# Second attention of a two-layer block: k is projected first in every tile, k's blocks are copied a tile earlier, the transpose of v is written scattered, the transpose of the probabilities moves into the next tile

**Profile.** How to read it: one execution, slowest core, us unless ns; L and a number is a source line. 1 busy time by engine, 2 the same in 40 slices (tenths; PEclk the granted TensorE clock), 3 DMA queues, 4 the chain that set the end, 5 groups by cost and what they waited for, 6 DMA issues and landing times.

```text
span 600.3 us, 9302 instructions
## 1 busy us (share of the span) xinstructions
PE 555.1 (92%) x3700; PEld 432.1 (72%) x3700; DVE 317.9 (53%) x474; ACT 247.8 (41%) x378; POOL 334.6 (56%) x318
## 2 busy tenths in 40 slices
PE   7877999999999999999999987989788789999996
PEld 5543454788888888888888866767667668888884
DVE  1898626563464543230016595777777554444066
ACT  0865776232222222220000019999999843333000
POOL 8793001007897576676598690445454349977611
PEclk9987999999999999999999997998998899999999
DMA  8321000003544432111122130000000003322112
GB/s 262 134 77 47 1 3 1 1 2 119 196 140 169 147 109 82 39 54 53 54 87 72 35 106 19 19 20 19 20 20 21 1 6 100 94 82 71 54 52 87
DMA packets 22924, 40.10 MB, mean 67 GB/s; under 512 B 2144, under 2 KB 4576, under 8 KB 22880
## 3 DMA queue, kind: packets, MB, share of 16 engines
q1 hardware_dynamic: 18368, 30.44, 16.3%
q10 hardware_dynamic: 4512, 9.04, 4.5%
HBM read 37.38 MB, written 2.10 MB: 66 GB/s over the span
## 4 chain that ended last, share of the span: by engine, by line
PE 68%; DVE 10%; ACT 9%; issue 9%; POOL 1%; DMA 1%; SPq 0%; POOLq 0%; DVEq 0%; ACTq 0%
PE banks L474 20%; PE banks L476 19%; PE banks L478 15%; ACT vbd L1000 5%; DVE smax L1103 4%; PE banks L567 3%; ACT kbd L987 2%; PE banks L552 2%; PE banks L708 2%; PE banks L526 1%; PE banks L602 1%; PE banks L611 1%; DMA b_qkv<-bqkv 1%; PE banks L725 1%; POOL rstd L348 1%
## 5 line engine op out<-in xcount | busy, mean ns | idle before, releaser
L474 PE MATMUL banks<-xh,ring 128*128 128x512 f32 x400 | 156.8, 392 | 0.8 <-DVE xl L1152 0.8
L476 PE MATMUL banks<-xl,ring 128*128 128x512 f32 x400 | 155.8, 390 | 1.6 <-issue 1.6
L463 POOL TENSOR_TENSOR ring<-raw,ring 128x512 fp32r<-128x512 f32 x75 | 100.5, 1340 | 5.9
L348 POOL TENSOR_TENSOR rstd<-mv,half 128x1 f32<-128x1 f32 x32 | 19.3, 604 | 146.2 <-DVE mv L1184 146.2
L476 PEld LDWEIGHTS banks<-xl,ring 128*128 128x128 f32 x400 | 75.1, 188 | 17.6 <-issue 2.2
L474 PEld LDWEIGHTS banks<-xh,ring 128*128 128x128 f32 x400 | 75.1, 188 | 17.1 <-DVE xl L1152 1.3
L478 PE MATMUL banks<-xh,ring 128*128 128x512 f32 x224 | 87.2, 389 | 0.0
L459 POOL TENSOR_TENSOR ring<-raw,uscale 128x512 fp32r<-128x512 f32 x42 | 44.8, 1066 | 57.1 <-PE banks L478 55.1
L915 ACT CAST hid<-hf 128x512 fp32r<-128x512 f32 x46 | 28.6, 621 | 109.3 <-DVE hf L1208 71.1
L474 PE MATMUL banks<-ring,hid 128*128 128x512 f32 x184 | 71.8, 390 | 0.0
L478 PE MATMUL banks<-ring,hid 128*128 128x512 f32 x184 | 71.6, 389 | 0.0
(11 more groups left out here) (138 smaller groups left out, 961.5 us busy)
## 6 DMA issues: line engine op xcount, KB each, us to landing
raw<-units SPq DMA_DIRECT2D x87, 256.0 KB, 2.6
scan<-units ACTq DMA_DIRECT2D x8, 1024.0 KB, 5.9
x_tok<-x SPq DMA_DIRECT2D x1, 2048.0 KB, 10.7
out<-x_tok SPq DMA_DIRECT2D x8, 256.0 KB, 2.0
xT<-xT SPq DMA_DIRECT2D x4, 256.0 KB, 5.7
xT<-xT SPq DMA_DIRECT2D x1, 1024.0 KB, 7.9
bias<-b SPq DMA_DIRECT2D x1, 768.0 KB, 4.2
w_qkv<-wqkv ACTq DMA_DIRECT2D x1, 384.0 KB, 3.2
```

Of the source, the lines that this page charges most:

```text
L348: nc.gpsimd.tensor_tensor(rstd[:, n % 2:n % 2 + 1], mv[:, n % 2, 1:2], half[:], ALU.pow)\
L463: nc.gpsimd.tensor_tensor(lo, w, hi.bitcast(F32), ALU.subtract).then_inc(w_ready, 1)
L474: nc.tensor.matmul(psum, sh, mh, start=first, stop=False)
L476: mm = nc.tensor.matmul(psum, sh, ml, start=False, stop=last and sl is None)
```

**Old kernel.**

| what | value |
|---|---|
| time, median of three runs | 599.44 us |
| the profiled execution's own time | 602.05 us |
| its span in the trace | 600.3 us |
| TensorE / VectorE / ScalarE / GpSimd busy over the span | 92% / 53% / 41% / 56% |
| from 428.0 to 442.0 us: TensorE, VectorE, ScalarE, GpSimd busy | 11.57, 10.88, 13.68, 7.12 us |
| from 346.0 to 489.0 us: the same | 117.97, 102.95, 119.57, 65.67 us |
| ScalarE, one tile: exponential, cast of x, copy of v | 1.06, 0.59, 0.59 us |
| ScalarE: copy from SBUF of 128x512 (the hidden product, L915) | 0.62 us |
| VectorE, evacuation of k | 0.68 us |
| first `kbd` copy starts; kT of tile 0 starts | 359.79; 357.83 us |
| last copy of v out of PSUM (tile 7) starts | 459.59 us |
| VectorE's transpose of the last tile's context starts | 477.82 us |
| last `xl` of the attention starts; TensorE's product that needs it starts | 488.44; 489.18 us |

**Computes.**

```python
def _L1_attn_ref(hidden_states, wq, bq, wk, bk, wv, bv, wl, bl):
    B, S, E = hidden_states.shape          # 2, 512, 512
    H, D = (32, 16)
    q = (hidden_states @ wq.T + bq).reshape(B, S, H, D)
    k = (hidden_states @ wk.T + bk).reshape(B, S, H, D)
    v = (hidden_states @ wv.T + bv).reshape(B, S, H, D)
    scores = jnp.einsum('bshd,bstd->bsht', q, k) / np.sqrt(D).astype(np.float32)
    probs = jax.nn.softmax(scores, axis=-1)
    context = jnp.einsum('bsht,bstd->bshd', probs, v).reshape(B, S, E)
    return context
...
x = _layernorm(x + _L1_attn_ref(x, ...), axis=-1)
x = _layernorm(x + _L1_ffn_ref(x, ...), axis=-1)   # gate, up, silu, down
```

**Change tried.** In every tile TensorE projects k before q, and VectorE evacuates and transposes k before q. ScalarE copies k's blocks of tile s within its tile s (before: in s + 1), behind block 0 of v of tile s - 1; v's blocks are spread between other work. The buffer `vT` is [32, 16] per partition where it was [16, 32], so VectorE's transpose of v writes scattered and ScalarE's copies read runs of 16. VectorE transposes the probabilities of tile s - 2 at the start of its tile s. After tile 7 the order changes on every engine: the scores of tile 7 and the context of tile 6 come ahead of the first gate product, the context of tile 7 behind the second; GpSimd makes blocks 2 and 3 of the last tile's v; in GpSimd's loop the bias of v comes ahead of the inverse deviation.

```diff
             bias_v = sb("bias_v", [P, E1, H1], F32, s2)
-            vT = sb("vT", [P, E1, 32], F32, s2)
+            vT = sb("vT", [P, 32, E1], F32, s2)
             pr = sb("pr", [P, 32, 32], F32, s2)
...
 
+            def last_value_blocks():
+
+                pool.wait_ge(dve_vT, TILES)
+                pool.wait_ge(pe_C1, TILES - 1)
+                for j in (2, 3):
+                    to = vbd[32 * j:32 * j + 32].rearrange("p (s g) i e -> p s g i e", g=4)
+                    for g in range(4):
+                        ins = nc.gpsimd.tensor_copy(to[:, :, g, j, 0:E1],
+                                                    vT[32 * g:32 * g + 32].rearrange("p (s i) e -> p s i e", i=4)[:, :, j, :])
+                        if (j, g) != (3, 3):
+                            step(ins)
+                ins.then_inc(pool_vbd, 1)
+                pool.wait_ge(pool_vbd, 1)
+
             ms(zeros[:].bitcast(F32), 0.0).then_inc(pool_zeros, 1)
...
                                                bias1[:, 2, :].rearrange("p (h e) -> p h e", h=H1)))
-                if U_GU1 + 3 <= u <= U_GU1 + TILES:
-                    shift_context(u - U_GU1 - 3)
                 if U_GU1 < u <= U_GU1 + TILES:
                     add_value_bias(u - U_GU1 - 1)
+                if U_GU1 + 3 <= u < U_GU1 + TILES:
+                    shift_context(u - U_GU1 - 3)
                 if u == U_GU1 + TILES:
+                    last_value_blocks()
+                    shift_context(5)
                     add_context(6)
+                    add_context(7)
                     shift_context(6)
-                    add_context(7)
                     shift_context(7)
...
                     pe.wait_ge(dve_ke, TILES)
+                    pe.wait_ge(dve_qe, TILES)
                 if k == 1 and layer == 1:
...
                 done, free = ((pe_q1, dve_qe), (pe_k1, dve_ke), (pe_v1, act_ve))[i]
-                if t == 0 and i == 0:
+                if t == 0 and i == 1:
                     pe.wait_ge(w_ready, U_GU1)
                     pe.wait_ge(dve_xl, TILES + 3)
-                if i == 0:
+                if i == 1:
                     pe.wait_ge(dve_xl, TILES + t + 1)
...
                 pe.wait_ge(dve_prT, t + 1)
-                pe.wait_ge(act_vbd, 4 * (t + 1))
+                pe.wait_ge(act_vbd, 4 * (t + 1) if t < 7 else 4 * t + 2)
+                if t == 7:
+                    pe.wait_ge(pool_vbd, 1)
                 if t == 0:
...
             for s in range(TILES):
-                project1(s, 0)
+                project1(s, 1)
                 if s >= 2:
                     context1(s - 2)
                 if s >= 1:
                     scores1(s - 1)
                 if s >= 3:
                     transpose_x(2, s - 3, 3)
-                project1(s, 1)
+                project1(s, 0)
                 project1(s, 2)
                 if s == 0:
                     transpose_x(1, 6, 6)
                     transpose_x(1, 7, 7)
+            scores1(7)
+            context1(6)
 
             def feed_forward1(w_lo):
                 gate_up(1, 0, w_lo)
-                context1(6)
-                scores1(7)
                 gate_up(1, 1, w_lo)
                 transpose_x(2, 5, 4)
                 context1(7)
+                gate_up(1, 2, w_lo)
                 transpose_x(2, 6, 5)
-                gate_up(1, 2, w_lo)
                 gate_up(1, 3, w_lo, lambda: transpose_x(2, 7, 6))
...
                         ins = nc.scalar.copy(to[:, :, g, j, 0:E1],
-                                             vT[32 * g:32 * g + 32].rearrange("p e (s i) -> p s e i", i=4)[:, :, :, j])
+                                             vT[32 * g:32 * g + 32].rearrange("p (s i) e -> p s i e", i=4)[:, :, j, :])
                 ins.then_inc(act_vbd, len(blocks))
...
             for s in range(TILES):
-                if s >= 1:
-                    k_blocks(s - 1)
                 if s >= 3:
                     normalise(s - 3)
                 if s >= 1:
-                    v_blocks(s - 1, (0, 1, 2))
+                    v_blocks(s - 1, (0,))
+                k_blocks(s)
+                if s >= 1:
+                    v_blocks(s - 1, (1,))
                 if s >= 3:
                     x_hi(2 * TILES + s - 3, 3)
                 if s >= 1:
+                    v_blocks(s - 1, (2,))
                     exp1(s - 1)
                     v_blocks(s - 1, (3,))
                 evacuate_v(s)
-            k_blocks(7)
+            v_blocks(7, (0,))
+            exp1(7)
+            v_blocks(7, (1,))
             normalise(5)
-            v_blocks(7, (0, 1, 2, 3))
-            exp1(7)
+            silu(1, 0)
+            x_hi(2 * TILES + 5, 4)
+            silu(1, 1)
+            hidden_hi(1, 0)
             normalise(6)
-            x_hi(2 * TILES + 5, 4)
-            silu(1, 0)
+            hidden_hi(1, 1)
             x_hi(2 * TILES + 6, 5)
-            hidden_hi(1, 0)
-            silu(1, 1)
-            hidden_hi(1, 1)
+            silu(1, 2)
             normalise(7)
-            silu(1, 2)
             hidden_hi(1, 2)
...
                     dve.wait_ge(act_vbd, 4 * t)
-                nc.vector.transpose(vT[:], vs[:]).then_inc(dve_vT, 1)
+                nc.vector.transpose(vT[:].rearrange("p i e -> p e i"), vs[:]).then_inc(dve_vT, 1)
 
...
             for s in range(TILES):
+                if s >= 2:
+                    turn_probs(s - 2)
                 if s >= 3:
                     moments(2 * TILES + s - 3)
                 if s >= 1:
                     turn_v(s - 1)
-                evacuate1(s, 0)
+                evacuate1(s, 1)
+                turn_k(s)
                 if s == 0:
                     x_lo(TILES + 6, 6)
                     x_lo(TILES + 7, 7)
                 if s >= 2:
                     turn_context(s - 2)
-                turn_q(s)
                 if s >= 1:
                     softmax1(s - 1)
                 if s >= 3:
                     x_lo(2 * TILES + s - 3, 3)
-                evacuate1(s, 1)
-                turn_k(s)
-                if s >= 1:
-                    turn_probs(s - 1)
+                evacuate1(s, 0)
+                turn_q(s)
+            turn_probs(6)
+            turn_v(7)
+            softmax1(7)
+            turn_context(6)
             moments(2 * TILES + 5)
-            turn_v(7)
-            turn_context(6)
-            softmax1(7)
+            turn_probs(7)
+            hidden_product(1, 0)
+            turn_context(7)
+            x_lo(2 * TILES + 5, 4)
+            hidden_product(1, 1)
+            hidden_lo(1, 0)
             moments(2 * TILES + 6)
-            turn_probs(7)
-            x_lo(2 * TILES + 5, 4)
-            turn_context(7)
-            hidden_product(1, 0)
-            x_lo(2 * TILES + 6, 5)
-            hidden_lo(1, 0)
-            hidden_product(1, 1)
             hidden_lo(1, 1)
             moments(2 * TILES + 7)
+            x_lo(2 * TILES + 6, 5)
             hidden(1, 2)
```

More of the change, by code:

```diff
@@ L195, in build @@
         pool_nmr = sem("pool_nmr")
+        pool_vbd = sem("pool_vbd")
         act_kbd = sem("act_kbd")
```

**Forecast.** ScalarE bound the old tile at 14.37 us; the new loop through ScalarE, GpSimd and VectorE was to take 15.65 us. With an earlier start and some 7 us won in the tail, about 4 us more: 603 us, range 595 to 613.

**Effect.** Run time went up by 2.8%.

The changed kernel takes 617.52 us, the median of four runs (614.34 to 618.41), against 599.47 us before: a ratio of 1.0282, 95% interval 1.0236 to 1.0328. It is slower by 18 us. The profiled execution after has a span of 616.3 us where the one before has 600.3 us, so 16.0 us of the loss can be read from the two traces. In the rows of after, the lines of the kernel have moved: the copy into `vbd` is L1020, the copy into `kbd` L1007, the transposes of k and v are L1334 and L1340, the bias of v is L374, v's copy out of PSUM L1030.

The account below looks back on a forecast made before the run.

Parts of the forecast that it names:

- its sum of the links: Second attention, from ScalarE's copy of v to the next tile's: the links sum to 15.65 us a tile, 1.3 more than before.
- The prices of the layout: Second attention: VectorE's transpose of v rises from 0.71 to about 1.15 us; ScalarE's copies fall from 0.428 to 0.31 us.
- the tail: Behind tile 7's v copy: no k blocks, half of v's blocks on GpSimd, scores and context earlier; some 7 us back.
- the prediction's moments: Tile 7's v copied at about 471 instead of 459.6 us; product needing the last tile at about 493 instead of 489.2.
- If the copies don't get cheaper: Case for ScalarE's copies of v's blocks: without the cheaper copies the kernel ends at about 612 us.
- A tile of about 13 us: Second attention, loop looser than counted: kernel ends at about 592 us; chance of faster by over 0.2%: 0.22.

**Why the prediction was right in direction and wrong in size.**

- **Main cause.** The change is slower because it closes a loop through four engines: ScalarE copies v out of PSUM, GpSimd adds its bias, VectorE transposes it and then evacuates and transposes the next tile's k, ScalarE copies k's blocks, and fourteen smaller operations later it copies the next v. A tile takes 15.52 us instead of 14.37, though in such a turn ScalarE is busy for only 11.95 us, TensorE for 11.8 and VectorE for 11.5. With ScalarE's copies of k's blocks put back to the start of the next tile, and nothing else, the busy times stay, a tile takes 13.04 us and the kernel 601.2 us instead of 617.5. This step of the prediction held: its sum of the links gave 15.65 us a tile, and tile 7's copy of v at about 471 us instead of 459.6, 11.4 us later; counted from the last work ahead of the second attention, it came 10.4 us later, of the 16.0 us between the two profiled executions.
- **The prices of the layout held.** ScalarE's copy of 128 elements read in runs of 16 takes 0.301 us (the prediction's estimate was 0.31), read with a stride 0.428; VectorE's transpose of v written scattered takes 1.10 us (the estimate was 1.15), in runs 0.71. The layout alone, in the old order, took the kernel to 594.9 us against 600.5. The Trainium skill, page "SBUF — State Buffer", section "Door 1: The DMA port swizzle", says that consecutive accesses within one 16-byte line run at full bandwidth and each step to a new line is penalised; the rows agree in direction, 0.127 us a copy for a stride of 128 bytes against runs of 64 bytes.
- **The step that failed is the tail.** The prediction said that the tail, the work behind tile 7's copy of v, "wins back some 7 us" and summed to 4 us more, where the kernel took 18 us more; measured from that copy to the last `xl` (the last tile's normalised output made ready for TensorE), the tail lost 2.9 us (31.7 instead of 28.9). That difference of 10 us is most of the miss. The sum had taken the move of the scores of tile 7 and the context of tile 6 ahead of the gate product for a gain and had no term for what it exposes: the runtime branch by which TensorE picks its code for the second feed-forward. In the old order the last semaphore wait ahead of the branch was that of tile 7's v product, and only 1.6 us of idle time showed, behind the fifth product of the feed-forward. In the new order the waits of these scores and this context stand right ahead of it, and TensorE idles for 3.7 us, and for 1.1 us three products later; the granted clock over the 5.8 us from the first of these products reads 0.50. With only these two pieces of work moved behind the branch, the gap was gone, the gate products ran at a granted clock of 1.00, the tail took 23.8 us and the kernel 609.7 us instead of 617.5. The Trainium skill, page "Runtime: NRT & Kernel Launch", section "Instruction fetch mechanics", says that a taken branch to instructions outside the fetched window must wait for their DMA. The trace has two packets of the instruction queue near the gap, at 477.0 and 480.5 us, but such packets also come where there is no gap (three from 465 to 475 us in the kernel with the two pieces moved), so no run shows that the gap is this fetch.
- **Some 2.8 us of the tail were mis-sized beside it.** With the branch hidden the tail still took 23.8 us where the prediction's moments (v's copy at 471, the product that needs the last tile at 493, 0.7 us behind its `xl`) leave about 21. In that kernel ScalarE, with v's last blocks to copy, stood 2.8 us for the context of tile 6, which TensorE does only behind the scores of tile 7, and these had waited 3.75 us for the transpose of q; then it stood 0.8 us for the softmax. No run took these waits away, so whether they are the 2.8 us stays open. Putting the context of tile 7 ahead of the second product of the feed-forward, with the branch hidden, made no difference that could be measured (609.35 us).
- **The rest** is not of the change: in the profiled execution after, the work ahead of the stage came 2.6 us later than before, and over the eight profiled executions of the kernels in this study that point varied by 3.5 us.
- **The two losses are separate.** With k's blocks in the old place and the scores and context behind the branch, the kernel took 593.7 us, 1.4% less than before. Of that gain the layout is the part that is shown: put alone into the kernel before, it took 594.9 us. From the last work ahead of the attention to its last `xl`, the profiled executions of these two kernels differ by 0.8 us only: with the other moves it is 6.4 us less up to tile 7's copy of v and 5.6 us more behind it.
- The figures for the other cases were too low too. "If the copies don't get cheaper, it ends at about 612": the changed kernel with the old layout, so with the dearer copies and v's cheaper transpose, took 622.7 us, at 16.48 us a tile and with the same exposed branch. A tile of about 13 us was to end the kernel at about 592 us: with k's blocks back a tile took 13.04 us and the kernel 601.2, and it took both moves to reach 593.7.

**What to carry to other kernels.**

In a pipeline of in-order engines, sum not only each engine's work per tile but every ring that goes through several engines and back: follow one value from its copy to the same copy a tile later, in each engine's program order. A move that lets an engine do a thing "earlier" can place it behind a handover that it used to cover. And look at where a runtime branch stands: here it cost nothing that showed when it stood ahead of work that waits for data anyway, and idle time and then clock when it stood right behind such waits.

**What the runs showed of the hardware.**

- The exposed branch cost TensorE 3.7 and 1.1 us of idle time, and the granted clock read 0.50 (1.2 of 2.4 GHz) over the 5.8 us behind the first gap; the same products without the gap ran at 1.00. Before, with the last waits further ahead of the branch, 1.6 us of idle time showed. Moving the branch ahead of the waits took 7.8 us off the kernel's time by the medians (6.6 us by the ratios).
- VectorE's 32x32 transposes of 32-bit values took 1.5 to 1.8 times as long here when they wrote scattered: 1.10 against 0.71 us for 512 elements a partition, 2.11 against 1.19 for 1,024. ScalarE's copy of 128 elements a partition from SBUF took 0.301 us when it read in runs of 16 and 0.428 us with a stride of 128 bytes; GpSimd's copy of the same shape took 0.29 and 0.39 us.
